# Spectral convolution block: one straight program without an image loop, transforms four channels ahead, matrices and weights in two buffers

## The diff under test

Every engine's program is one row of steps t from -36 to 511, all written out with constants in place of the loop's register. The transforms of channel f run in step f - 36, four channels ahead of the strips, and the stored planes have four buffers where they had two. `gmat` and the five tensors of weights have two buffers, chosen by the image's parity; the intermediate copies in `next_...` go. The products for the gates, the matrix, the rows and the planes move from the convolution's and the transforms' banks to the transposes' bank, into a free half (matrix, rows, planes) and into its unused columns, all in one place of the step; the statistics begin six steps earlier, and matrix, rows and planes are made in steps 26, 4, 5 and 6. The matrix is copied out by VectorE and no longer by ScalarE. At the start the statistics of image 0 have buffers of their own, most other constants are loaded behind them, and the transforms begin before the setup of the convolutions' weights has ended.

```diff
-AHEAD = 2
+AHEAD = 4
+EARLY = 6
+WAYS = 4
...
-        next_freq, next_fft = sb("next_freq", [N, 2 * G]), sb("next_fft", [N, G])
-        next_bias, next_rb, next_w0 = sb("next_bias", [N, 1]), sb("next_rb", [N, 2]), sb("next_w0", [N, G])
-
         cur_tab = sb("cur_tab", [N, 10])
-        cur_rb = sb("cur_rb", [N, 3, 2])
-        cur_bf = sb("cur_bf", [N, 1])
-        cur_freq = sb("cur_freq", [N, 2 * G])
-        cur_fft = sb("cur_fft", [N, G])
-        cur_w0 = sb("cur_w0", [N, 3, 2, G])
+        cur_rb = [sb(f"cur_rb{i}", [N, 3, 2]) for i in range(2)]
+        cur_bf = [sb(f"cur_bf{i}", [N, 1]) for i in range(2)]
+        cur_freq = [sb(f"cur_freq{i}", [N, 2 * G]) for i in range(2)]
+        cur_fft = [sb(f"cur_fft{i}", [N, G]) for i in range(2)]
+        cur_w0 = [sb(f"cur_w{i}", [N, 3, 2, G]) for i in range(2)]
         el = sb("el", [N, 2, N])
-        gmat = sb("gmat", [N, 3, N])
+        gmats = [sb(f"gmat{i}", [N, 3, N]) for i in range(2)]
...
+        first_raw = [carve(2 * PIECE) for _ in range(PIECES // 2 - 3)]
+        first_raw += [stat_raw[0][:, :], stat_raw[1][:, :], first_raw[0]]
...
-        planes_sb = [carve(5, N) for _ in range(2)]
+        planes_sb = [carve(5, N) for _ in range(WAYS)]
...
-        ps_mlp = ps_c0
-
-
-        MEANS, VARIANCES, LAYERS, SIGMOIDS, SINES, PRODUCTS, SUMS = (PIECES + 1 + j for j in range(7))
+        ps_mlp = ps_ht
+        spare = ps_ht[:, 2 * N:4 * N]
+
+
+        AGGREGATE, MEANS, VARIANCES, SCALES, LAYERS, SIGMOIDS, TURNS, TABLE, MATRIX, MIXING, FFTS, SUMS = (
+            PIECES - EARLY + j for j in range(12))
+        KEEP, ROW_PARTS, PLANE_PARTS = 2, 4, (5, 6)
+        FIRST, STEPS = -S - AHEAD, NS * S
...
-        def channel_in(n, s):
-
-            return (n + 1, s + AHEAD) if s + AHEAD < S else (n + 2, s + AHEAD - S)
-
-        def channel_out(n, s):
-
...
-
-            first = isinstance(n, int) and n < 0 and s == -AHEAD
-            return not first and has_in(s - 1, front, ahead)
+        def place(t):
+
+            n, s = divmod(t, S)
+            return n, s, s // GROUP, s % GROUP
+
+        def channel_in(t):
+
+            f = t + S + AHEAD
+            return divmod(f, S) if 0 <= f < NS * S else None
+
+        def channel_out(t):
+
+            return channel_in(t - 1)
+
+        def stage_at(t, at_, images):
+
+            q, off = divmod(t - at_, S)
+            q += images
+            return q if off == 0 and images - 1 <= q < NS else None
+
+        def second_next(t, at_):
+
+            return stage_at(t, at_, 2)
+
+        def next_image(t, at_):
+
+            return stage_at(t, at_, 1)
+
+        def pieces_at(t):
+
+            q, j = divmod(t + EARLY, S)
+            q += 2
+            if t == FIRST:
+                return [(1, i) for i in range(EARLY - AHEAD + 1)]
+            return [(q, j)] if 1 <= q < NS and j < PIECES else []
+
+        def steps(first, step):
+
+            for t in range(first, STEPS):
+                step(t)
...
-            for t in range(PIECES // 2):
-                if t >= 2:
-                    sp.wait_ge(piece_sb, 2 * (t - 1))
-                load_stats(0, t, t % 2)
-                for dst, src, loaded in small[2 * t:2 * t + 2]:
-                    sp.dma_start(dst, src).then_inc(loaded, 16)
-            assert len(small) <= PIECES
+            for t in range(PIECES // 2 - 1):
+                load_stats(0, t, t % 2, first_raw[t], start_in[t // 2])
             sp.wait_ge(ones_sb, 1)
             for par in range(2):
                 sp.dma_start(scr_k_img[par, :, NP - 1, :], ones[:, :]).then_inc(ones_out, 16)
-            sp.wait_ge(credited, 1)
-
-            def load_raw(m, c, first=False):
+            for dst, src, loaded in small[:len(small) // 2]:
+                sp.dma_start(dst, src).then_inc(loaded, 16)
+            sp.wait_ge(piece_sb, 2)
+            load_stats(0, PIECES // 2 - 1, 1, first_raw[PIECES // 2 - 1], start_in[PIECES // 4 - 1])
+            for dst, src, loaded in small[len(small) // 2:]:
+                sp.dma_start(dst, src).then_inc(loaded, 16)
+
+            def load_raw(f):
...
+            def stats_ahead(t):
+                q, j = divmod(t + EARLY + 2, S)
+                q += 2
+                if 2 <= q < NS and j < PIECES or q == 1 and EARLY - AHEAD + 2 <= j < PIECES:
+                    sp.wait_ge(piece_sb, q * PIECES + max(j - 2, 0))
+                    load_stats(q, j // 2, j // 2 % 2, stat_raw[j // 2 % 2][:, :], stat_in[j // 2 % 2])
+
+            def step(t):
+                n, s, g, k = place(t)
+                u, f = t + 2, t + 2 + S + AHEAD
+                strip_loads = k % 2 == 0 and 0 <= u < STEPS
+                if t == -2:
+                    sp.wait_ge(credited, 1)
+                if strip_loads:
+                    load_pixels(u)
+                    if u % S:
+                        load_planes(u)
+                if k % 2 == 0:
+                    if f < NS * S:
+                        load_raw(f)
+                    stats_ahead(t)
+                if strip_loads and u % S == 0:
+                    load_planes(u)
+                tout = channel_out(t)
+                if tout is not None:
+                    store_channel(*tout)
+                m = next_image(t, PLANE_PARTS[1] + 1)
+                if m is not None:
+                    store_constants(m)
...
             def make_g(m):
-                pe.wait_ge(t_sb, done(m * S - 1))
                 pe.wait_ge(el_sb, done(m))
-                mm(ps_t[:, 0:2 * N], ET, el[:, :, :], start=True, stop=True).then_inc(g_ps, 1)
+                mm(spare, ET, el[:, :, :], start=True, stop=True).then_inc(g_ps, 1)
 
             def make_rows(m):
                 pe.wait_ge(tab_sb, done(m))
-                pe.wait_ge(y_sb, done(m * S - 1))
-                pe.wait_ge(h_sb, done(m * S - 1))
-                for k, bank in enumerate((ps_y, ps_h)):
-                    for j, a in enumerate((0, 2, 1)):
-                        last = mm(bank[0:2, j * N:(j + 1) * N], cur_tab[:, 4 * k + a:4 * k + a + 2],
-                                  ET, start=True, stop=True)
+                for j, a in enumerate((0, 2, 1)):
+                    for k in range(2):
+                        last = mm(spare[j * G:j * G + 2, k * N:(k + 1) * N],
+                                  cur_tab[:, 4 * k + a:4 * k + a + 2], ET, start=True, stop=True)
                 last.then_inc(row_ps, 1)
 
-            def make_planes(m):
+            def make_planes(m, k):
                 pe.wait_ge(row_sb, done(m))
-                pe.wait_ge(ht_sb, done(m * S))
+                mm(spare, prow[:, k, 0, :], prow[:, k, 1:3, :], start=True, stop=True).then_inc(pl_ps, 1)
+
+            def beside(t):
+
+                if FIRST < t < STEPS + FIRST:
+                    pe.wait_ge(ht_sb, before(t - FIRST))
+                for at_, stage, taken in ((MEANS, group_means, dev_sb), (VARIANCES, group_variances, veps_sb),
+                                          (LAYERS, first_layers, hidw_sb), (SIGMOIDS, second_layers, logit_sb),
+                                          (SUMS, constant_sums, new_sb)):
+                    q = second_next(t - 1, at_)
+                    if q is not None:
+                        pe.wait_ge(taken, q + 1)
+                    q = second_next(t, at_)
+                    if q is not None:
+                        stage(q)
+                q = second_next(t - 1, MATRIX)
+                if q is not None:
+                    pe.wait_ge(g_sb, done(q))
+                q = second_next(t, MATRIX)
+                if q is not None:
+                    make_g(q)
+                m = next_image(t - 1, ROW_PARTS)
+                if m is not None:
+                    pe.wait_ge(row_sb, done(m))
+                m = next_image(t, ROW_PARTS)
+                if m is not None:
+                    make_rows(m)
                 for k in range(2):
-                    last = mm(ps_ht[:, k * 2 * N:(k + 1) * 2 * N], prow[:, k, 0, :],
-                              prow[:, k, 1:3, :], start=True, stop=True)
-                last.then_inc(pl_ps, 1)
-
-            def sample(n, front, back, follows=False, ahead=True):
-                m, q = n + 1, n + 2
...
-                        products(s, 0, 3)
-                strips(n, step)
-
+                    m = next_image(t - 1, PLANE_PARTS[k])
+                    if m is not None:
+                        pe.wait_ge(pl_sb, done(2 * m + k))
+                    m = next_image(t, PLANE_PARTS[k])
+                    if m is not None:
+                        make_planes(m, k)
+
+            def step(t):
+                n, s, g, k = place(t)
+                tin, tout = channel_in(t), channel_out(t)
+                if t == 0:
+                    pe.wait_ge(credited, 1)
+                if t >= 0:
+                    first_conv(n, s)
+                    mixes(n, s, g, k)
+                elif tout is not None:
+                    transforms_out(*tout)
```

(196 more changed lines are left out.)

659 lines of the change are left out of this document (184 added, 475 removed).

## The computation

```python
def _conv(x, ...):
    x_0, x_05, x_1 = (x[:, :C0], x[:, C0:C - C0], x[:, C - C0:])
    Y0 = _gate(_mlp(x_0.mean((2, 3)), gsp_w1, ...), C0)
    x_0 = _group_conv(x_0, conv0_w[None] * Y0[..., None, None], conv0_b, 1)       # 3x3, gated weights
    gap = x_05.mean((2, 3))
    alpha = 0.1 + 0.8 * jax.nn.sigmoid(_mlp(gap, alpha_w1, ...))[:, 0]
    Y = _gate(_mlp(gap, gfreq_w1, ...), 2 * C1)
    Fre = _frft2d(x_05, _frft_mat(H, alpha), _frft_mat(W, alpha))                 # matrices differ per image
    Mix = jnp.concatenate([Fre.real, Fre.imag], axis=1)
    Mix = _group_conv(Mix, conv05_w[None] * Y[..., None, None], conv05_b, 0)      # 1x1, gated
    Fre_out = jax.lax.complex(Mix[:, :C1], Mix[:, C1:])
    IFRFT = jnp.abs(_frft2d(Fre_out, _frft_mat(H, -alpha), _frft_mat(W, -alpha))) / (H * W)
    Y1 = _gate(_mlp(x_1.mean((2, 3)), gfft_w1, ...), 2 * C0)
    fre = jnp.fft.rfft2(x_1)
    mix = _group_conv(jnp.concatenate([fre.real, fre.imag], axis=1),
                      conv1_w[None] * Y1[..., None, None], conv1_b, 0)            # 1x1, gated
    x_1 = jnp.fft.irfft2(jax.lax.complex(mix[:, :C0], mix[:, C0:]), s=(H, W))
    out = jnp.concatenate([x_0, IFRFT, x_1], axis=1)
    return conv3x3(out, conv2_w) + conv2_b
return x + _conv(_gn(x), ...)                                                     # _gn: 32 groups, eps 1e-5
```

## The kernel as it stood

| | |
|---|---|
| median of 3 runs | 3,878.97 us (3,875.39 to 3,886.55) |
| profiled execution: time, span | 3,869.51 us, 3,867.7 us |
| TensorE busy | 3,610.2 us, 93% |
| TensorE weight loads (overlap) | 2,583.8 us, 67% |
| VectorE / ScalarE busy | 2,965.9 us, 77% / 3,007.3 us, 78% |
| GpSimd busy | 1,378.7 us, 36% |
| moved by the transfers | 860.58 MB, mean 223 GB/s |

### Its profile

How to read it: one execution, slowest core, us unless ns; L and a number is a source line. 1 busy time by engine, 2 the same in 40 slices (tenths; PEclk the granted TensorE clock), 3 DMA queues, 4 the chain that set the end, 5 groups by cost and what they waited for, 6 DMA issues and landing times.

```text
span 3867.7 us, 152795 instructions
## 1 busy us (share of the span) xinstructions
PE 3610.2 (93%) x53676; PEld 2583.8 (67%) x53676; DVE 2965.9 (77%) x8249; ACT 3007.3 (78%) x6906; POOL 1378.7 (36%) x904
## 2 busy tenths in 40 slices
PE   3789999999999999999999999999999999999877
PEld 2667776767767676676767767676676767767555
DVE  3478887878778788787878778788787878777776
ACT  2588887878878788787878878788787878888774
POOL 1023343433333343343433333343343433333344
PEclk9999999999999999999999999999999999999999
DMA  5788887969878797887969879797887969878654
GB/s 152 222 224 222 248 244 203 263 185 263 235 224 250 200 257 214 241 245 201 268 181 263 236 221 252 202 256 214 242 242 203 265 182 261 237 202 216 189 158 120
DMA packets 798016, 860.58 MB, mean 223 GB/s; under 512 B 63590, under 2 KB 661300, under 8 KB 797172
## 3 DMA queue, kind: packets, MB, share of 16 engines
q1 hardware_dynamic: 797172, 849.82, 78.3%
HBM read 576.81 MB, written 272.76 MB: 220 GB/s over the span
## 4 chain that ended last, share of the span: by engine, by line
PE 76%; ACT 10%; issue 6%; DVE 5%; DMA 2%; POOL 1%; SPq 0%; ACTq 0%; DVEq 0%; POOLq 0%
PE bank L764 34%; PE bank L703 9%; PE bank L726 9%; PE bank L684 7%; PE bank L746 3%; PE bank L714 2%; PE bank L713 2%; PE bank L741 2%; ACT arena L1001 2%; PE bank L693 1%; PE bank L694 1%; PE bank L715 1%; PE bank L743 1%; ACT dr L1040 1%; DMA planes<-arena 1%
## 5 line engine op out<-in xcount | busy, mean ns | idle before, releaser
L764 PE MATMUL bank<-tb,u 96*32 96x256 f32 x27648 | 1616.5, 382 | 18.2 <-DVE arena L1429 17.9
L1172 POOL TENSOR_TENSOR arena<-arena 32x512 f32<-32x512 f32 x512 | 662.6, 1294 | 2362.6 <-ACT arena L1003 2344.5
L764 PEld LDWEIGHTS bank<-tb,u 96*32 96x32 f32 x27648 | 854.4, 109 | 609.6 <-issue 89.1
L1447 DVE SCALAR_TENSOR_TENSOR arena<-dr 96x256 f32<-96x256 f32 x513 | 406.7, 793 | 472.4 <-ACT dr L1021 467.1
L1040 ACT ACTIVATE dr<-bank,b0c 32x128 f32<-32x128 f32 x1024 | 368.2, 360 | 450.5 <-PE bank L726 439.0
L726 PE MATMUL bank<-arena,cur_w 128*32 128x128 f32 x12288 | 452.2, 281 | 148.0 <-ACT arena L992 72.8
L726 PEld LDWEIGHTS bank<-arena,cur_w 128*32 128x32 f32 x12288 | 329.1, 111 | 320.0 <-ACT arena L992 203.9
L703 PE MATMUL bank<-gmat,tsb 128*128 128x256 f32 x2048 | 532.0, 382 | 11.4 <-ACT arena L1029 10.4
L1001 ACT ACTIVATE arena<-bank 32x384 f32<-32x384 f32 x1024 | 492.6, 481 | 39.8 <-PE bank L750 18.8
L1139 POOL TENSOR_TENSOR arena<-arena 128x1024 f32<-128x1024 f32 (+1 forms) x193 | 457.4, 2370 | 59.6 <-POOL arena L1172 58.6
L703 PEld LDWEIGHTS bank<-gmat,tsb 128*128 128x128 f32 x2048 | 384.7, 190 | 75.8 <-issue 25.0
(11 more groups left out here) (160 smaller groups left out, 5948.7 us busy)
## 6 DMA issues: line engine op xcount, KB each, us to landing
planes<-arena SPq DMA_DIRECT2D x512, 320.0 KB, 4.5
stat_raw<-in_x SPq DMA_DIRECT2D x192, 512.0 KB, 5.1
arena<-planes SPq DMA_DIRECT2D x256, 384.0 KB
arena<-in_x SPq DMA_DIRECT2D x704, 128.0 KB, 4.2
arena<-in_x SPq DMA_DIRECT2D x176, 384.0 KB, 4.6
out<-arena SPq DMA_DIRECT2D x176, 384.0 KB, 4.2
arena<-in_x SPq DMA_DIRECT2D x256, 256.0 KB, 3.9
arena<-planes SPq DMA_DIRECT2D x256, 256.0 KB
```

The lines of the kernel that those rows point to most:

```text
L764: last = mm(bank[j * G:(j + 1) * G, w * 2 * N:(w + 1) * 2 * N], u2[:, m, dw, third * G:(third + 1) * G], tb[:, g % 2, m, 2 * quarter:2 * q ...
L1172: pool.tensor_tensor(sq[G:2 * G, 0, :], sq[G:2 * G, 0, :], sq[G:2 * G, 1, :], ALU.add).then_inc(sum_sb, 1)
L1447: stt(low[0:C], span(was, 2), -4.0, span(was + 2, 2), ALU.mult, ALU.add).then_inc(low_sb, 1)
```

## A guess before measuring

The prediction took TensorE to bound the kernel, so only its idle time, lower clock and small products could go: 51.7 + 23 + 22 + 14 - 5 = 106 us off 3,879, forecast 3,773 us, range 3,740 to 3,815.

## Measured

Faster: a run takes 3.1% less time than it did.

The changed kernel takes 3,759.68 us (median of 4 runs, 3,756.29 to 3,766.43) beside 3,877.38 us for the kernel before: a ratio of 0.9694, 95% interval 0.9673 to 0.9715, about 118 us less.

A forecast was written before the change was run, and what follows sets the result against it.

The forecast's parts named there:

- The loop's jump, 51.7 us of gaps: Between strip 31 and the next image's strip 0: thirteen TensorE gaps at the loop's turns, 51.7 us, go.
- The half clock behind the jump, 23 us: Behind each gap: 24 products and following mixes, slowed by a lower clock, regain 1.8 us a turn, 23 us in all.
- The waits for the normalised strip and for the gates' products, 22 us: TensorE's 22.6 us wait for the two-activation strip and some 12 us of gates' product waits shrink, 22 us gained.
- The gates' products in the transposes' bank: Gates' products leave the convolution's bank: some 12 us of their waits for dr shrink, counted within the 22 us.
- The small products of an image, which were only to move: Per image, sums for weights, matrices and planes, about 3 us, stay and only move.
- The start, 14 us: Before the first matrix: statistics' loads no longer wait for buffers, nor the matrix for the setup, 14 us gained.
- Two steps more of transforms alone, two strips more without them, 5 us back: At start and end: 8 us lost, of which four plane buffers return some 3.
- Four channels ahead: At start and end: two more steps of transforms alone, about 3.5 us each, and two strips without them, cost 8 us.
- The strongest way to slower: Transfers and VectorE cause new TensorE waits, 10 us per image, 150 in all, ending at 3,923 us; slower 0.05.

## Looking back

### Why the prediction was right

The change made the kernel 118 us faster (3,877.4 to 3,759.7 us); the forecast was 106 us less, 3,773 us. The main cause is the loop over images: written out alone, with nothing else changed, it takes the kernel from 3,872.0 to 3,799.6 us, 72 us less. By the spans of the profiled executions, 103 us apart, the other parts give 18 us at the start, 11 us over images 0 to 14, 2 us in the transforms alone, and nothing at the end; 4.6 of the 11 us are one image of the written-out kernel, which took 230.2 us where the others took 225.6.

The sum came out better than its terms. For images 0 to 14 it had 97 us and 84 were measured; for the start 14 against 18; for the two more steps of transforms alone 5 us lost against 1 gained. That these errors cancel to 106 against 103 is luck. Within images 0 to 14 two terms that were to give 45 us in all gave about 15, and 23 us less busy time of TensorE, nearly all of which the forecast put at nothing, stood in for them.

- **The loop's jump, 51.7 us of gaps.** Right in kind, a little high in number. Each of twelve turns had a gap of 4.0 us before strip 0 for which the profile names nothing, 48.5 us in all; the thirteenth gap within the 51.7 us, 3.3 us long, stood before the last image, outside the loop, and stays when the loop is written out. With the loop written out strip 0 starts at once though every tensor still has one buffer and the banks are shared as before, so the gap was no wait for data. The Trainium skill, page "Runtime: NRT & Kernel Launch", section "Instruction fetch mechanics", says that a taken branch to a page outside the window stalls on fetching it, and that straight code is prefetched. The traces agree in that the gap comes with the loop and goes with it, in that nine packets of instructions cluster in the 8 us about a turn against two at the same seam written out, and in that the straight program moves no more instructions (8.91 MB against 10.75 MB); that the 4 us are spent waiting for those packets no row shows.
- **The half clock behind the jump, 23 us.** Right about what stood behind each gap: the step of strip 0 took 8.3 us there and takes 6.6 at full clock, 1.7 us for each of twelve turns. Wrong in what became of it. In the middle images the kernel before was granted half clock twelve times over 3.4 us, the kernel with only its loop written out six times, and the changed kernel ten times, now behind a wait of 1.97 us for ScalarE; the mean granted clock of the whole span is 0.987 before and 0.986 after. At about 1.5 us a stretch the term gave 3 us and not 23.
- **The waits for the normalised strip and for the gates' products, 22 us.** This is the term that failed: 11.5 us of it came, and none from ScalarE. I took the wait for the strip at an image's edge, which ScalarE makes with two activations (22.6 us), for the cost of those activations and of the matrix copies beside them. It was the backlog of ScalarE's table loads. Sigmoid and sine are used once an image, and each takes two table loads of 1.28 us, away from the square root's table and back, in steps in which ScalarE has little room. In the middle images TensorE waited for ScalarE's strips 42 us before (23.5 and 18.7 us) and 43 us after (41.1 and 2.3 us): only the line changed. With both functions replaced by a copy, so that no table is switched, all but 2.3 us of these waits and the half clock vanish in the middle images, and the changed kernel falls by 64.5 us to 3,695.2 us. Making the same replacement in the kernel before with its loop written out also removes both waits, with the activations and the copies where they were. One step later for all the stages changed nothing (3,759.5 us).
- **The gates' products in the transposes' bank.** The forecast gave it a part of those 22 us. What did go is the wait of these products for VectorE to empty the bank that they shared with the first convolution, 11.5 us in the middle images; but with the loop alone written out it was already down to 4.9 us, so the new banks can claim no more than those. They are worth more than shows: without table switches that wait is 19.8 us with the old banks and none with the new ones, and an image takes 223.5 against 220.7 us. With the switches an image takes 225.6 us either way. The table loads hide what the new order is worth.
- **The small products of an image, which were only to move.** They also got shorter: the twelve products for the rows take 1.47 us on end in the kernel before and 0.62 us in the changed one, where they write into three groups of partitions in turn. Over 15 images that is some 13 of the 23 us by which TensorE is less busy there (3,325.3 to 3,302.6 us); the rest, and whether the partitions are the reason, is open.
- **The start, 14 us.** It gave 18.2 us. The first product waits for the statistics for 28.1 us instead of 39.2, with all but the last of their loads issued without waiting for a buffer; on the way to the first transform the wait for the setup (5.3 us) is gone and the one for the matrix's parts fell from 8.9 to 5.0 us.
- **Two steps more of transforms alone, two strips more without them, 5 us back.** It was 1 us gained: 36 steps of transforms alone take 105.9 us where 34 took 108.1. The four plane buffers are the reason the forecast had: TensorE's wait for the copies of the planes fell from 10.4 to 1.1 us, and is 10.4 us again when the distance and the buffers are taken back.
- **Four channels ahead.** The forecast saw only its cost. It is what lets the turn of the image be a step like any other: with two ahead and two buffers the changed kernel takes 3,802.8 us, because the store of the last channel ends so late that strip 0's planes arrive up to 4.0 us after TensorE wants them in the middle images. In the kernel with only its loop written out the transforms are also two ahead and this wait is absent, so it was not the jump's gap that hid it; I take it to be the long last step of an image, 10.9 us against 7.6, which is not tested.
- **The strongest way to slower,** transfers and VectorE as new limits in every image, did not come: VectorE is 79% busy, and in the middle images TensorE waits for ScalarE alone.

### What to carry to other kernels

A loop's turn can be priced in the trace where the kernel has the same seam once in the loop and once written out: here the seam just behind the loop had no gap and took 11.0 us against 15.3, 4.3 us a turn, and writing the loop out brought 6.4 us an image (232.0 to 225.6 us), as the half clock behind the gap went as well. Count the turns, one fewer than the passes, and look up where each wait of a total stands. A wait that is put down to one instruction may be an engine's backlog from the step before: look back on the waiting engine's timeline for the item that made it late, since moving work beside the named line will only move the wait. When a long step at a seam is made short, ask which transfers had used it. And where several changes go in together, compare the time of one middle image with that of the simplest of them alone: here it was 225.6 us for both.

### What the runs showed of the hardware

The turn of the loop cost a gap of about 4 us on TensorE, and VectorE stood idle over it as well (2.73 us, also for nothing named); twelve turns of twelve brought half the granted clock for 3.4 us. Shorter waits were so only at times: one of 1.97 us, after one of 1.19 us in the step before, in ten of the 13 middle images of the changed kernel; one of 1.81 us in none of them in the kernel before, but in five with only its loop written out; and one of 1.5 us in five with its loop written out and the table switches left out. The length of the last wait alone does not decide it.

The table loads in ScalarE's timeline of the changed kernel stand back to back with their neighbours:

```profile
776.38 0.39 ACT L972 ACTIVATE tsb<-bank 128x256 f32<-128x256 f32 x1
776.79 1.28 ACT L983 ACT_TABLE_LOAD   x1
778.08 0.63 ACT L983 ACTIVATE dr<-arena 32x512 f32<-32x512 f32 x1
778.74 0.60 ACT L953 ACTIVATE arena<-arena,cur_rb 128x256 f32<-128x256 f32 x1
779.35 1.28 ACT L910 ACT_TABLE_LOAD   x1
```

A switch costs 1.3 us here. The Trainium skill, page "ScalarE: Activation LUTs", section "What ACT_TABLE_LOAD costs", gives 1,283 ns for the load, which the trace confirms, and a drain of 1,380 ns beside it, which these rows don't show; the measurement decides.
